# One line of steps for the embedding and attention stages of a vision-tower layer

## The edit

`phase_a` and `phase_b` become one line of `STEPS` = 181 steps without loops. In step s the engines embed tile s and work on attention of tile s - 40 (`u`), and the steps between follow at fixed distances. The chain that turns a batch's sum into `m_at` sits in steps 6 and 7 of the following batch. The embedded rows are written to `h_rows` in memory and read back for the attention; `xnT` becomes a ring of 40 tiles. The weights of the experts are no longer split in the setup but in the steps after the last embedding, in pairs of experts. The buffers in PSUM are fewer: embedding has one bank instead of two, the turned rows and the keys share a bank, the second product shares one with the turned second rows, and the first product has one. The three loops over the steps that the diff shows are those of TensorE, ScalarE and VectorE, in this order.

```diff
+        h_rows = nc.dram_tensor("h_rows", (B * NT, D), F32, kind="Internal").ap()
...
-RING = 16
+RING = 12
+TR = 6
+LEAD = TILES + 8
+HA = 8
+STEPS = ALL + LEAD + 13
...
+            def spill(t):
+                sp.wait_ge(h_kept, t + 1)
+                sp.dma_start(h_rows[row_tile(t), :], h_a[:, t % HA, :]).then_inc(h_spilled[t % HA], 16)
+            def load_h(t):
+                sp.wait_ge(h_spilled[t % HA], 16 * (t // HA) + 16)
+                if t >= RING:
+                    sp.wait_ge(out_stored[t % RING], 16 * (t // RING))
+                sp.dma_start(h_b[:, t % RING, :], h_rows[row_tile(t), :]).then_inc(h_in[t % RING], 16)
...
+            def turn(t):
+                pe.wait_ge(xn_made, t + 1)
+                if t == 1:
+                    pe.wait_ge(xnT_lo_made, t)
+                if t >= 2:
+                    pe.wait_ge(k2_made, t - 1)
+                for d in range(DC):
+                    mm = pe.transpose(half(1, 0)[:, d * P:d * P + P], xn32[:, t % 2, d * P:d * P + P], ident[:, :])
+                mm.then_inc(xn_turned, 1)
+            def keys(t):
+                pe.wait_ge(xnT_hi_made, min(t + 2, ALL))
+                pe.wait_ge(xnT_lo_made, min(t + 2, ALL))
+                o = half(1, 1)
...
+            def product_2(u):
...
+                pe.wait_ge(q2_split, u + 1)
+                if u >= 1:
+                    pe.wait_ge(p2_used, u)
+                if u >= 6:
+                    pe.wait_ge(xn2T_made, u - 5)
+                for c in range(DC):
+                    mm = three(pe, half(6, 0), q2_hi[:, u % 2, c, :], q2_lo[:, u % 2, c, :], m_at[:, b % 2, 0, c, :],
+                               m_at[:, b % 2, 1, c, :], c == 0, c == 1)
...
+            def turn_2(t):
+                pe.wait_ge(xn2_lo_made, t + 1)
+                pe.wait_ge(p2_used, min(t + 6, ALL))
...
+                o = half(6, 0).bitcast(F16)
...
+            for s in range(STEPS):
+                u = s - LEAD
+                if s < ALL:
+                    embed(s)
+                if 0 <= s - 4 < ALL:
+                    turn(s - 4)
+                if 0 <= u - 6 < ALL:
+                    turn_2(u - 6)
+                if 0 <= s - 6 < ALL:
+                    add_kx(s - 6)
+                if 0 <= u < ALL:
+                    product_2(u)
+                    product_1(u)
+                if 0 <= s - 5 < ALL:
+                    keys(s - 5)
+                if s % 4 == 0 and 0 <= u + 4 < ALL:
+                    queries((u + 4) // 4)
+                if s % 4 == 2 and 0 <= u - 10 < ALL:
+                    route((u - 10) // 4)
+                b, k = chain_at(s)
+                if k == 6:
+                    turn_kx(b)
+                if k == 7:
+                    sum_m(b)
+                if s % 4 == 3 and 0 <= u + 1 < ALL:
+                    sum_norms((u + 1) // 4)
+                if s % 4 == 3 and 0 <= u - 11 < ALL:
+                    ranks((u - 11) // 4)
...
+            for s in range(STEPS):
+                u = s - LEAD
+                if 0 <= s - 4 < ALL:
+                    normalise(s - 4)
+                if 0 <= s - 6 < ALL:
+                    scale_keys(s - 6)
+                if 0 <= u - 5 < ALL:
+                    normalise_2(u - 5)
+                if s // 4 + 1 < ALL // 4:
+                    x_high(s // 4 + 1, s % 4)
+                if s < ALL:
+                    keep_h(s)
+                if 0 <= s - 4 < ALL:
+                    xnT_high(s - 4)
+                if 0 <= u - 6 < ALL:
+                    keep_turned(u - 6)
+                if 0 <= u + 1 < ALL:
+                    q2_high(u + 1)
+                if s % 4 == 1 and 0 <= u + 3 < ALL:
+                    squares((u + 3) // 4)
+                    fourth_powers((u + 3) // 4)
...
+                if 0 <= s - 5 < ALL:
+                    square_keys(s - 5)
...
+                if s >= ALL + 9 and s % 2 == 1 and (s - ALL - 9) // 2 < 8:
+                    weights_high((s - ALL - 9) // 2)
...
+            for s in range(STEPS):
+                u = s - LEAD
...
+                if 0 <= u - 1 < ALL:
+                    add_attention(u - 1)
...
+                if 0 <= s - 4 < ALL:
+                    xn_low(s - 4)
+                if 0 <= s - 6 < ALL:
+                    k2_low(s - 6)
+                if s // 4 + 1 < ALL // 4:
+                    x_low(s // 4 + 1, s % 4)
+                if s < ALL:
+                    h_stats(s)
+                if 0 <= s - 4 < ALL:
+                    xnT_low(s - 4)
...
+                    if 0 <= u - 12 < ALL:
+                        place((u - 12) // 4)
...
+                if s % 4 == 3 and 0 <= u - 11 < ALL:
+                    choose((u - 11) // 4)
+                if 0 <= s - 5 < ALL:
+                    key_scale(s - 5)
...
```

More of the change, by code:

```diff
@@ L129, in build @@
[L129 to L148, removed]
@@ new lines, in build @@
+        q4_lo = sb("q4_lo", [P, CT], F32R)
+        xn2_32 = sb("xn2_32", [P, 2, D], F32)
+        xrow = sb("xrow", [P, RING, XR], F16)
+        xn2T = sb("xn2T", [P, TR, 2 * D], F16)
+        kxs = sb("kxs", [P, DC, D + 1], F32)
+        k4acc = sb("k4acc", [P, 2, D], F32)
+        att = sb("att", [P, 2, D], F32)
+        kxT = q4[:, 0, :]
+        m32 = q4[:, 1, :].rearrange("p (c d) -> p c d", c=DC)
+        with ExitStack() as a_only:
+            w_tok = sb("w_tok", [P, 2, KC, D], F32R, a_only)
+            x_raw = sb("x_raw", [P, 4, XQ], F32, a_only)
+            x_hi = sb("x_hi", [P, 2, XC], F32R, a_only)
+            x_lo = sb("x_lo", [P, 2, XC], F32R, a_only)
+            h_a = sb("h_a", [P, HA, D], F32, a_only)
+            xn32 = sb("xn32", [P, 2, D], F32, a_only)
+            xn_hi = sb("xn_hi", [P, 4, D + 2], F16, a_only)
+            xn_lo = sb("xn_lo", [P, 4, D + 2], F16, a_only)
+            k2 = sb("k2", [P, 2, D], F32, a_only)
+            k2_hi = sb("k2_hi", [P, 2, D], F16, a_only)
+            k2_lo = sb("k2_lo", [P, 2, D], F16, a_only)
+            k4 = sb("k4", [P, 2, D], F32, a_only)
@@ new lines, in build @@
+        mask = sb("mask", [P, NBLOCKS, 2], I32)
+        spare_u = sb("spare_u", [P, NBLOCKS, 2], U32)
+        land_u = sb("land_u", [P, NBLOCKS, UC], U32)
+        row_u = sb("row_u", [P, NBLOCKS], U32)
+        b_e = sb("b_e", [P, NBLOCKS], F32)
+        blk_e = sb("blk_e", [P, NBLOCKS], U32)
+        pad_u = sb("pad_u", [P, E], U32)
+        y = [y_all[:, 2 * D * n:2 * D * n + 2 * D] for n in range(YR)]
+        stage = [y_all[:, 4 * D * n:4 * D * n + 4 * D] for n in range(3)]
+        g32 = [g32_all[:, n, :] for n in range(UC)]
@@ L202, in build, with tail, turned @@
+        def tail(rows, x, dt=F32):
+            return rows[:, :, 2 * D:XR].bitcast(dt)[:, :, x]
+        def turned(x, d, t, n=1):
+            at = t % LEAD * P
+            return xnT[:, x, d, at:at + n * P]
         bank = [ctx.enter_context(nc.psum_tensor(f"bank{n}", [P, 512], F32)) for n in range(8)]
@@ L263, in three @@
             return eng.matmul(o, hi, w_lo, start=False, stop=last, skip_group_check=free)
[L265 to L279, removed]
         def run_c(eng, step, last):
@@ new lines, in _ @@
+            for q in range(4):
+                load_x(1, q)
+            for s in range(STEPS):
+                u = s - LEAD
+                if 0 <= s - 1 < ALL:
+                    spill(s - 1)
+                if 1 <= s and s + 7 < ALL:
+                    load_x((s + 7) // 4, (s + 7) % 4)
+                if 0 <= u + 3 < ALL:
+                    load_h(u + 3)
+                if 0 <= u - 6 < ALL:
+                    store_base(u - 6)
+                if s >= ALL + 8 and s % 2 == 0 and (s - ALL - 8) // 2 < 10:
+                    load_weights((s - ALL - 8) // 2)
@@ L507, in phase_b, with embed @@
-            def phase_b(b):
-                def queries(first, before):
-                    pe.wait_ge(q2_made, before)
-                    for f in range(DC):
-                        for d in range(DC):
-                            hi, lo = [xnT[:, x, d, ds(first * P, CT)] for x in range(2)]
-                            w_hi, w_lo = [w_q[:, x, d, f * P:f * P + P] for x in range(2)]
-                            mm = three(pe, bank[6 + f][:, :], w_hi, w_lo, hi, lo, d == 0, d == 1)
-                    mm.then_inc(q_made, 1)
-                queries(0, b * CHUNKS)
+            def embed(g):
+                s, par = g % 4, g // 4 % 2
+                if s == 0:
+                    pe.wait_ge(x_hi_done, g + 4)
+                    pe.wait_ge(x_lo_done, g + 4)
+                if g >= 1:
+                    pe.wait_ge(h_kept, g)
+                b, k = chain_at(g)
+                if k == 7:
+                    pe.wait_ge(kxT_kept, b + 1)
+                if k == 8 or g == TILES + 8:
+                    pe.wait_ge(m_ready, b + 1)
+                o = half(0, 0)
+                for k in range(KC):
+                    at = k % 4 * XQ + (2 * s + k // 4) * V
```

(167 more changed lines are left out.)

1370 lines of the change are left out of this document (568 added, 802 removed).

## The program it belongs to

```python
# x: (4, 64, 512, 64); 4 batches of 64*64 = 4096 tokens, 256 wide
def _L0_tok_ref(x, W):            # embedding
    ...
    patches = jnp.transpose(patches, (0, 4, 2, 3, 1))   # 16 long, every 8
    xf = jnp.fft.rfft(patches, axis=-2, norm='ortho')
    ...
    x_emb = x_emb @ W.T
def _L0_attn_ref(x, W_qkv, b_qkv, W_out, b_out):
    ...
    q = q - jnp.mean(q, axis=2, keepdims=True)
    k = k - jnp.mean(k, axis=2, keepdims=True)
    ...
    k2 = _l2_normalize(k2 / (k2s + EPS_DIV), axis=-2)   # over all tokens of a batch
    q2 = _l2_normalize(q2 / (q2s + EPS_DIV), axis=-1)
    kv = jnp.einsum('bnc,bnd->bcd', k2, v)
    t2 = jnp.einsum('bnc,bcd->bnd', q2, kv) / math.sqrt(N)
    attn = v + t2
    return attn @ W_out + b_out
# _L0_ffn_ref: 8 experts, the best 2 of a router, 256 wide, GELU
h = _L0_tok_ref(x, L0_tok_W)
h = h + _L0_attn_ref(_layernorm(h, axis=-1), ...)
h = h + _L0_ffn_ref(_layernorm(h, axis=-1), ...)
```

## The kernel as it stood

| | before |
|---|---|
| median time | 1937.49 us |
| the profiled execution's own time | 1946.17 us |
| its span | 1944.3 us |
| busy: TensorE, VectorE, ScalarE, GpSimd | 79%, 61%, 55%, 40% |

### One profiled run, no edit

How to read it: one execution, slowest core, us unless ns; L and a number is a source line. 1 busy time by engine, 2 the same in 40 slices (tenths; PEclk the granted TensorE clock), 3 DMA queues, 4 the chain that set the end, 5 groups by cost and what they waited for, 6 DMA issues and landing times. The chain is left out here.

```text
span 1944.3 us, 52394 instructions
## 1 busy us (share of the span) xinstructions
PE 1544.0 (79%) x13539; PEld 1337.9 (69%) x13540; DVE 1188.3 (61%) x4047; ACT 1071.1 (55%) x2624; POOL 777.8 (40%) x662
## 2 busy tenths in 40 slices
PE   6899887499788389978749988833887878778886
PEld 5899566499666389947639976632666767667765
DVE  7566587266568446648726657845556556555654
ACT  2577587278668357748627775831334434334433
POOL 0011035311105601103541110561767768667877
PEclk9899998699999689989969999966989999999998
DMA  5221023322003332102332200333777778767876
GB/s 200 83 65 49 7 83 117 109 74 67 8 23 120 116 92 62 48 2 83 109 121 69 67 13 25 121 115 100 116 115 117 126 117 132 118 114 119 135 116 98
DMA packets 131652, 173.60 MB, mean 89 GB/s; under 512 B 16832, under 2 KB 105408, under 8 KB 131008
## 3 DMA queue, kind: packets, MB, share of 16 engines
q0 software_dynamic: 51168, 69.37, 20.9%
q1 hardware_dynamic: 80352, 102.66, 18.0%
HBM read 83.46 MB, written 88.50 MB: 88 GB/s over the span
## 5 line engine op out<-in xcount | busy, mean ns | idle before, releaser
L1363 POOL DMA_INDIRECT out<-xnT,row_at x270 | 430.8, 1596 | 197.4 <-ACT xnT L886 80.4
L1346 POOL DMA_INDIRECT xs_rows<-scr,slot_u x256 | 251.1, 981 | 378.1 <-DVE slot_u L1214 308.3
L261 PE MATMUL bank<-w_tok,x_hi 128*128 128x256 f32 x1024 | 301.5, 294 | 0.0
L1333 POOL TENSOR_TENSOR k4acc<-k4acc,scr 128x256 f32<-128x256 f32 x128 | 94.4, 738 | 514.7 <-ACT scr L738 514.7
L262 PE MATMUL bank<-w_tok,x_lo 128*128 128x256 f32 x1024 | 291.5, 285 | 0.0
L263 PE MATMUL bank<-w_tok,x_hi 128*128 128x256 f32 x1024 | 291.4, 285 | 0.0
L873 ACT ACTIVATE scr<-bank,col 128x256 f32<-128x256 f32 x270 | 113.1, 470 | 261.1 <-PE bank L263 260.1
L261 PEld LDWEIGHTS bank<-w_tok,x_hi 128*128 128x128 f32 x1024 | 197.4, 193 | 1.7
L262 PEld LDWEIGHTS bank<-w_tok,x_lo 128*128 128x128 f32 x1024 | 197.7, 193 | 0.0
L263 PEld LDWEIGHTS bank<-w_tok,x_hi 128*128 128x128 f32 x1024 | 196.9, 192 | 0.0
L261 PE MATMUL bank<-scr,w 128*128 128x256 f16 x540 | 153.6, 284 | 48.2 <-issue 43.7
(11 more groups left out here) (240 smaller groups left out, 4610.7 us busy)
## 6 DMA issues: line engine op xcount, KB each, us to landing
x_raw<-x_in SPq DMA_DIRECT2D x132, 288.0 KB, 2.8
x_raw<-xs_rows SPq DMA_DIRECT2D x135, 259.0 KB
out<-h SPq DMA_DIRECT2D x128, 128.0 KB, 2.0
out<-xnT,row_at POOLq DMA_INDIRECT x270
h<-w_in SPq DMA_DIRECT2D x2, 2048.0 KB, 10.9
xs_rows<-scr,slot_u POOLq DMA_INDIRECT x256, 2.8
xs_rows<-h SPq DMA_DIRECT2D x9, 259.0 KB, 2.6
scr<-w_tok_in SPq DMA_DIRECT2D x1, 1024.0 KB, 5.0
```

Of the source, the lines that this page charges most:

```text
L261: eng.matmul(o, hi, w_hi, start=first, stop=False, skip_group_check=free)
L1333: pool.tensor_tensor(k4acc[:, :], k4acc[:, :], k4[:, (n - 6) % 2, :], ALU.add).then_inc(k4_added, 1)
L1346: pool.indirect_dma_start(xs_rows, bass.IndirectOffsetOnAxis(slot_u[:, c % 2, s, x:x + 1], 0), xrow[:, r, :].bitcast(F32), None).then_inc( ...
L1363: pool.indirect_dma_start(out, bass.IndirectOffsetOnAxis(row_at[:, r, hh:hh + 1], 0), y[r][:, hh * D:hh * D + D], None, compute_op=ALU.add)\
```

## A guess before measuring

A loop through ScalarE's copy, products and keys was taken to bound joint steps, the gain being the gaps: 200 + 713 + 185 = 1098 against 1248 us, 150 less, and setup about 13 less; predicted 1775 us, range 1690 to 1870.

## Measured

Change in run time: +1.2%.

| | before | after |
|---|---|---|
| median time | 1937.49 us | 1965.14 us |
| ratio to before, 95% interval | | 1.0123 [1.0082, 1.0164] |
| span of the profiled execution | 1944.3 us | 1963.0 us |
| first embedded tile kept | 62.3 us | 51.7 us |
| first addition of the experts to the output | 1349.4 us | 1375.0 us |

The changed kernel is 1.2% slower. The expert stage is the same; all of the difference arises ahead of it. The stretches of the changed kernel (columns as in the earlier trace rows): embedding alone, joint steps, attention alone, experts.

A forecast was written before the change was run, and what follows sets the result against it.

The forecast's parts named there:

- The gaps are worth about 58 us a batch: Before the experts: 316 us a batch against 258 for 32 tiles of each stage; 58 go to summing chain, filling, draining, meeting.
- 40 steps of embedding alone at 5.0 us: Start of the joined line, before attention begins: 40 steps at 5.0 us each, 200 us in sum.
- the loop over the copy of the turned rows: Joint steps: ScalarE's copy, products, keys, square, normalisations, x_hi, back to the copy; some 8 us, taken as 8.1, 713 for 88.
- Attention alone at 3.6 us a tile: After the last embedding: 40 attention tiles at 3.6 us, with the tail and the expert weights 185 us.
- The setup 13 us shorter: Setup before the first tile: it loses two splits of 4096 columns, 6.4 us each, about 13 us.
- The spilled rows fit: Embedded rows written to memory and read back: the 32 MB fit, as DMA is under a third busy in both stages.
- The strongest way to the other side: Joint steps: bursts of routing and squares every fourth step stall three engines; 10.5 us a step, 1985 us; slower: chance 0.09.

## Afterwards

### Why the prediction was wrong

The forecast was 1775 us; measured were 1965.14 us, 1.2% more than the 1937.49 before (ratio 1.0123 [1.0082, 1.0164]).

**Main cause.** Joining the stages took away the gaps between batches, which saved 191 us, but every pace of the new line is slower than the two stages had been, which cost 228 us: 40 steps of embedding alone at 5.87 us (63 us), 87 joint steps at 8.63 us instead of 8.09 for both stages one after the other (47 us), and 41 tiles of attention alone at 6.47 us instead of 3.60 (118 us). Behind the first and part of the last stand buffers: with eight PSUM banks for two stages at once, keys, turned rows and the second product share banks where each had two, and turned second rows share one of them. With the early keys in another bank the first 40 steps took 35 us less; with the turned second rows in another bank, and ScalarE's copy of them one place later, attention alone took 29 us less; with the split of the experts' weights left out it took 13 us less. All three together gave 1868.5 us, 97 less than the changed kernel. That is 3.5% under the kernel before, but that kernel also does the split, in its setup.

- **The gaps are worth about 58 us a batch: right.** The forecast got 4.46 and 3.6 us a tile by dividing busy stretches by counts of matmuls. By the starts of one instruction a tile the paces inside a batch were 4.49 and 3.60, so the gaps were 316 - 259 = 57 us a batch.
- **40 steps of embedding alone at 5.0 us: mis-sized.** They took 5.87, 35 us more in all. The forecast did see that the keys now wait for the split of the tile just turned, but not its price: TensorE waited 23 us for it in 150 us. With that wait removed the step was 4.99 us.
- **A joint step of 8.1 us, set by the loop over the copy of the turned rows: size off by 0.5 us (46 us over 87 steps), and the loop not the one that was named.** Taking the copy out of TensorE's way, together with a change of ScalarE's order, saved 0.09 us a step. With a third of the embedding's matmuls left out as well, three steps of every four took as long as with them (7.31 instead of 7.33 us in the shortest), and only the step with the queries' matmuls got shorter, by 0.96 us. What the trace shows in the shortest step is a loop of 7.3 us: keys, square, scale, low part of the scaled keys, sum, products, keys, in which VectorE works off the attention's instructions in between. No run shortened that loop, and what bounds the longer steps stays open.
- **Attention alone at 3.6 us a tile, in all 185 us with its tail and the weights: this is the step that failed.** The 41 tiles took 265 us, 6.47 us each, and 73 us more passed until the experts' first addition, of which 44 lie behind the stretch that the forecast counted (before, that addition came 44 us after it). So 294 us stand against 185; these 109 us are more than half of the 190 by which the forecast was off. The pace was carried over from a stage with two banks for each product and an order of instructions of its own, to a remnant of a line whose order was laid out for joint steps. Shared bank and split explain 53 of the 118 us that are too many (265 to 212.5). Two banks for each product gave nothing further: a group of four tiles took 17.69 us with them and without, where 3.60 us a tile would be 14.4. There no engine was busy for more than 13.7 us, so the order in which the engines wait for each other is what is left; that is argued, not shown. Some 10 us more went to two steps in which VectorE makes the rows of the experts' second biases, which the forecast didn't price. The part of the lower granted clock, 0.76 in the changed kernel, wasn't separated.
- **The setup 13 us shorter: nearly right.** The first embedded tile was kept at 51.7 us instead of 62.3, 10.6 us earlier.
- **The spilled rows fit: right.** DMA was 36% busy in the joint stretch, and from 480 to 820 us TensorE waited for no transfer. The expert stage took 618 us against 619.
- **The strongest way to the other side, a joint step of 10.5 us because bursts every fourth step stall the engines: not what happened.** The steps do differ, 9.2, 7.8, 7.8 and 9.6 us in a group of four, but the mean was 8.63. The loss was spread over three stretches, and the two ends together lost more than the middle.

The Trainium skill, Perfetto Trace Analysis, section Optimization Strategy, says that interleaving stretches with different limits may improve performance. This case's trace shows a limit to it: embedding filled TensorE, and attention was held by no engine but kept TensorE busy for 82% and VectorE for 86% of the time from 260 to 320 us, so there was little free TensorE time to fill, and a joint step at 8.63 us is longer than 8.09. The Trainium skill's same page, section Matmuls, advises independent matmul groups to rotate through different PSUM banks; the runs agree for two shared banks, with 35 and 29 us given back, while second banks for the two products gave nothing.

### What to carry to other kernels

Joining two stages saves their gaps once, but the joint step has to be priced by its loops: follow one result around all engines in their order, with every instruction of the other stage that stands between. Count what the two stages need of PSUM together before assuming that each keeps its pace, and price the ends, where one stage runs alone in an order and with buffers made for two. Read a pace from inside a stage: an average from its first tile to its last also holds the first tiles, which pass faster (4.23 and 3.29 us here, against 4.49 and 3.60).

### What the runs showed of the hardware

- VectorE's low part of the scaled keys and GpSimd's addition to `k4acc` slow each other when they run at once. Before they took 485 and 739 ns; in the changed kernel 956 and 948 ns in the median. While embedding runs alone they do not overlap there, and the low part takes 485 ns. In a step of the kernel with a third less embedding work both lie on each other (605.57 to 606.52 and 605.85 to 606.80 us). Both read two operands from on-chip memory. With the three edits together the two overlap in only about half of the joint steps (the low part's median there is 486 ns instead of 964), and the mean step is 8.55 us instead of 8.63, so this overlap is not the main part of its length; no run took it away whole. The rows of the changed kernel:

```profile
L1380 POOL TENSOR_TENSOR k4acc<-k4acc,k x124: 719/948/995, 80.5 to 1085.3; 128x256 f32<-128x256 f32 x124
```

```profile
L1056 DVE SCALAR_TENSOR_TENSOR k_lo<-k,k_scale,k_hi x128: 451/956/998, 74.5 to 1085.6; 128x256 f16<-128x256 f32 x128
```

The Trainium skill, SBUF — State Buffer, section Who interferes with whom, says that a VectorE instruction with two inputs in SBUF contends with a GpSimd instruction that reads SBUF. These rows agree: in that step the two end 1.23 us after the first start, close to the sum of 485 and 739 ns, 1.22 us.

- In the stretch of attention alone TensorE's clock keeps falling to the lower of its two levels, 1.2 instead of 2.4 GHz: the mean granted clock of 20 us stretches lies between 0.63 and 0.89. After 2.80 us of waiting it is 0.50 from 1186 to 1190 us, and the same matmul that takes 0.42 us there takes 0.27 us seven microseconds later, when the clock is 1.00, in the changed kernel:

```profile
1184.46 0.58 PE L565 MATMUL bank<-ident,xrow 128*128 128x128 f16 x4 [2.80 <-DVE att L1133]
...
1188.11 0.42 PE L288 MATMUL bank<-w_vo,xnT 128*128 128x256 f16 x1
...
1194.86 0.27 PE L288 MATMUL bank<-w_vo,xnT 128*128 128x256 f16 x1
```

So waits can make a stretch longer a second time. TensorE's 1347 matmuls from 1040 to 1320 us were busy for 179 us, 133 ns each, where attention before took 102 ns each (49.3 us for 485): some 42 us more by an estimate from these rows. How much of the 118 us this is, no run separated; with the three edits a group of four tiles took 17.69 us at a clock of 1.00, and with two banks a product another took the same at 0.82.

- Less work for TensorE can cost clock. With a third of the embedding's matmuls left out the granted clock from 480 to 820 us was 0.94 instead of 0.99, and the third step of a group, which takes 7.31 us at a clock of 1.00, took 8.68 us at 0.80 (start:end, length, busy time by engine, granted clock, share of DMA, GB/s):

```profile
633.16:641.84 8.68, 7.88 (x74) 6.93 (x75) 5.56 (x13) 6.00 (x17) 2.82 (x4) 0.80 0.38 112
```
